# Fewer expert weight blocks copied ahead to bf16, and the second norm's modulated copies split over two engines

### Which function is being tuned?

```python
def adaln_block(x, c, W):                       # x [4, 2048, 2048], 16 heads of 128
    sa, ca, ga, sb, cb, gb = split(silu(c) @ wmod)      # [4, 6, 1, 2048]
    h = layernorm(x) * (1 + ca) + sa
    x = x + ga * attention(h)                   # causal, then W_O
    h = layernorm(x) * (1 + cb) + sb
    scores = h @ gate_w.T                       # 8 experts, top 2, softmax over the two
    routed = sum over the two of w * expert(h)  # silu(h wg) * (h wu) @ wd, hidden 1024
    shared = silu(h @ sh_gate.T) * (h @ sh_up.T) @ sh_down.T    # hidden 2048
    return x + gb * (routed + sigmoid(h @ se_gate_w.T) * shared)
```

### Which lines change?

Three things are changed. (1) Of each expert's 8 chunks of the hidden dimension only the first 6 are copied to bf16 (84 blocks, not 112); copies are issued in heads 0 to 11, which takes up all 84 at 7 a head, and no remainder is issued behind a head. The gate and up blocks of chunks 6 and 7 are loaded into the ring from float32. (2) In c_c the second half of the modulated copies of a token block goes to ScalarE instead of VectorE. (3) sh_half alternates between its two PSUM banks and two of the banks that the experts' down projection uses.

```diff
@@ -250,7 +250,7 @@
     d_x1 = nc.dram_tensor("x1d", [LC, 128, D], F32)
     d_tab = nc.dram_tensor("tab", [NE * 1024, 16], I32)
     d_y = nc.dram_tensor("yd", [NE * 1024, D], F32)
-    d_wb = nc.dram_tensor("wbf", [NE - 1, 2 * HC, 128, DC * 128], BF16)
+    d_wb = nc.dram_tensor("wbf", [NE - 1, 12, 128, DC * 128], BF16)
     d_out = nc.dram_tensor("out", [LC, 128, D], F32, kind="ExternalOutput")
 
     es = ExitStack()
@@ -856,11 +857,15 @@
                     [n2_t[l], sc_free[half]] if k == 0 else (), inc=(k == 7))
             for k in range(8):
                 dc = half * 8 + k
-                sc_free[half] = h2_ev[l] = P.op(V, lambda v, dc=dc, k=k, half=half: v.tensor_scalar(
-                    h2[:, h0 + dc * 128:h0 + (dc + 1) * 128],
-                    sc_bf[:, half * 1024 + k * 128:half * 1024 + (k + 1) * 128],
-                    modc[:, 48 + dc:49 + dc], modc[:, 32 + dc:33 + dc], ALU.mult, ALU.add),
-                    [tp, mod_done[15], mod_done[19], pe_att, act_att] if k == 0 else ())
+                dst = h2[:, h0 + dc * 128:h0 + (dc + 1) * 128]
+                src = sc_bf[:, half * 1024 + k * 128:half * 1024 + (k + 1) * 128]
+                w = [tp, mod_done[15], mod_done[19], pe_att, act_att] if k == 0 else ()
+                if half == 0:
+                    sc_free[0] = h2_ev[l] = P.op(V, lambda v, dc=dc, dst=dst, src=src: v.tensor_scalar(
+                        dst, src, modc[:, 48 + dc:49 + dc], modc[:, 32 + dc:33 + dc], ALU.mult, ALU.add), w)
+                else:
+                    sc_free[1] = h2_es[l] = P.op(S, lambda s, dc=dc, dst=dst, src=src: s.activation(
+                        dst, src, AF.Identity, scale=modc[:, 48 + dc:49 + dc], bias=modc[:, 32 + dc:33 + dc]), w)
         n2_free[l % 2] = tp
 
     def c_d(l):
@@ -868,11 +873,13 @@
             trf_tok[0] = P.op(T, lambda t, dc=dc: t.matmul(
                 trf[:, l * 9:l * 9 + 9], h2[:, l * 2048 + dc * 128:l * 2048 + (dc + 1) * 128],
                 gsew[:, dc * 9:dc * 9 + 9], start=(dc == 0), stop=(dc == DC - 1)),
-                [h2_ev[l], tr_free[0]] if dc == 0 else (), inc=(dc == DC - 1))
-
-
-
-    casts = [(e, hc, w) for e in range(1, NE) for hc in range(HC) for w in range(2)]
+                [h2_ev[l], h2_es[l], tr_free[0]] if dc == 0 else (), inc=(dc == DC - 1))
+
+
+
+
+    NCAST = 6
+    casts = [(e, hc, w) for e in range(1, NE) for hc in range(NCAST) for w in range(2)]
     s_cast = [DSem(P, f"s_cast{e}") for e in range(1, NE)]
     cast_t = {}
 
@@ -930,11 +937,11 @@
                 if h == NH - 1 and it[1:] == (3, 3):
                     fill.add(slot15b())
             fill.pull(total * w / GAPS)
-            if h < 14 and it[0] == "T" and it[1:] != (0, 0):
+            if h < 12 and it[0] == "T" and it[1:] != (0, 0):
                 cast_some(1 if it[1] < 3 or it[2] % 2 == 0 else 0)
         if h < NH - 1:
             fill.drain()
-        if h == 13:
+        if h == 11:
             cast_some(len(casts))
     pe_att = (P.sem[T], P.cnt[T])
     act_att = (P.sem[S], P.cnt[S])
@@ -960,7 +967,7 @@
             usrc += [d_shg[i, :, :], d_shu[i, :, :]]
         else:
             for hc in range(HC):
-                if i == 0:
+                if i == 0 or hc >= NCAST:
                     usrc += [d_wg[i, hc, :, :], d_wu[i, hc, :, :]]
                 else:
                     uwait[len(usrc) - 4] = uwait[len(usrc) - 3] = [cast_t[i]]
@@ -970,23 +977,31 @@
     ring2.want(usrc[0:4])
 
     gu_free = [sc_free[2], sc_free[3]]
+    dn = [pj[:, 0:512], pj[:, 512:1024], pz[:, :]]
+    dn_free = []
+    sh_n = [0]
+    sh_act = [None]
 
     def sh_half(c, half, bufs):
+
+        first = sh_n[0] % 2 == 0
+        sh_n[0] += 1
+        ps = [sc[:, 1024:1536], sc[:, 1536:2048]] if first else dn[0:2]
+        fr = gu_free if first else dn_free
         for w in range(2):
             buf, ld = bufs[w]
             for dc in range(DC):
                 tm = P.op(T, lambda t, dc=dc, buf=buf, w=w: t.matmul(
-                    sc[:, 1024 + w * 512:1536 + w * 512], buf[:, dc * 128:(dc + 1) * 128],
+                    ps[w], buf[:, dc * 128:(dc + 1) * 128],
                     bass.AP(h2, half * 4 * 2048 + dc * 128, [[LC * 2048, 128], [2048, 4], [1, 128]]),
                     start=(dc == 0), stop=(dc == DC - 1)),
-                    [ld, gu_free[w]] + [h2_ev[half * 4 + k] for k in range(4)] if dc == 0 else (),
+                    [ld, fr[w]] + [x[half * 4 + k] for k in range(4) for x in (h2_ev, h2_es)] if dc == 0 else (),
                     inc=(dc == DC - 1))
             dst = acts[:, c * 1024 + half * 512:c * 1024 + (half + 1) * 512]
             if w == 0:
-                gu_free[0] = t_si = P.op(S, lambda s, dst=dst: s.activation(dst, sc[:, 1024:1536], AF.Silu),
-                                         [tm] + acts_free)
+                fr[0] = t_si = P.op(S, lambda s, dst=dst, ps=ps: s.activation(dst, ps[0], AF.Silu), [tm] + acts_free)
             else:
-                gu_free[1] = P.op(V, lambda v, dst=dst: v.tensor_mul(dst, dst, sc[:, 1536:2048]), [tm, t_si])
+                fr[1] = sh_act[0] = P.op(V, lambda v, dst=dst, ps=ps: v.tensor_mul(dst, dst, ps[1]), [tm, t_si])
         return tm
 
     def sh_all(c):
@@ -1009,6 +1024,7 @@
         ring2.free.append([o_last[(0, min(3, (i - 4) // 4))]])
     ring2.want(usrc[4:], uwait)
     acts_free = [o_last[(0, 3)]]
+    dn_free.extend([pj_free[0], pj_free[1], pz_free[0]])
     b01 = [ring2.get() for _ in range(4)]
     sh_half(0, 1, b01[0:2])
     c_c(1)
@@ -1143,8 +1159,6 @@
     s_y = [DSem(P, f"s_y{i}") for i in range(3)]
     yp_free = [o_last[(0, 3)]] * 3
     y_rot = [0]
-    dn = [pj[:, 0:512], pj[:, 512:1024], pz[:, :]]
-    dn_free = [pj_free[0], pj_free[1], pz_free[0]]
     dn_wait = [pz_free[1]]
     dn_rot = [0]
     y_all = {}
@@ -1350,7 +1364,7 @@
                 tm = P.op(T, lambda t, c=c, r=r, l=l, cs=cs: t.matmul(
                     pd[r], acts[:, c * 1024 + l * 128:c * 1024 + (l + 1) * 128], sb[c][0][:, cs],
                     start=(c == 0), stop=(c == 15)),
-                    [sb[c][1]] + ([pd_free[r], gu_free[1]] if c == 0 else []), inc=(c == 15))
+                    [sb[c][1]] + ([pd_free[r], sh_act[0]] if c == 0 else []), inc=(c == 15))
             pd_free[r] = a = P.op(V, lambda v, r=r, l=l, g1=g1, cs=cs: v.scalar_tensor_tensor(
                 g1[:, cs], pd[r], sg[:, l:l + 1], g1[:, cs], ALU.mult, ALU.add), [tm, rt, t_sg])
             a = P.op(V, lambda v, g1=g1, cs=cs: v.tensor_mul(g1[:, cs], g1[:, cs], gb_b[:, cs]), [a] + gbd)
```

More of the change, by code:

```diff
@@ L836, in build_nc @@
     h2_ev = {}
+    h2_es = {}
     trf_tok = [None]
```

### What did one profiled run look like?

The page is one execution under the profiler, slowest core; times in us unless marked ns, Lnnn a source line. Parts: engine busy times, 40 slices in busy tenths (PEclk is TensorE's granted clock), DMA queues, the critical chain, the costliest instruction groups (busy, mean ns, idle before and its releaser), DMA issues.

```text
span 2177.0 us, 30371 instructions; the slowest of 8 cores (2156.4 to 2177.0 us)
## 1 busy us (share of the span) xinstructions
PE 1904.2 (87%) x11971; PEld 1109.3 (51%) x11971; DVE 773.2 (36%) x1445; ACT 454.6 (21%) x692; POOL 330.1 (15%) x577
## 2 busy tenths in 40 slices
PE   2459899999999999993737888999999999999698
PEld 1225556666666666661413444556556556655243
DVE  3532344444444444442514662111111111110077
ACT  2331322222232222220201111010111111111011
POOL 1110110111111111111200013222212211211121
PEclk9678888999999999996859999999999999999899
DMA  9996489999999999999998466889889999989976
GB/s 215 229 207 99 68 108 142 118 135 128 141 130 130 137 132 133 135 131 131 131 156 190 154 162 113 152 196 201 244 205 232 243 228 232 220 246 184 227 262 250
DMA packets 84946, 374.39 MB, mean 172 GB/s; under 512 B 14144, under 2 KB 14784, under 8 KB 74816
## 3 DMA queue, kind: packets, MB, share of 16 engines
q0 software_dynamic: 67520, 296.03, 80.0%
q1 hardware_dynamic: 17280, 76.34, 10.3%
HBM read 539.61 MB, written 101.32 MB: 294 GB/s over the span
## 4 chain that ended last, share of the span: by engine, by line
PE 72%; DMA 12%; DVE 8%; issue 3%; another core or an unknown queue 2%; ACT 2%; POOL 0%; DVEq 0%; SPq 0%; ACTq 0%; POOLq 0%
PE sc L1159 12%; PE sc L978 10%; PE pj L598 10%; PE pj L564 9%; PE pj L580 5%; PE pj L1183 5%; DMA rA<-wmod 4%; PE pj L816 4%; PE pj L419 3%; PE sc L666 3%; PE pz L738 3%; DMA gy<-yd,slots 3%; PE pz L1183 2%; DMA xl<-ximg 2%
## 5 line engine op out<-in xcount | busy, mean ns | idle before, releaser
L1159 PE MATMUL sc<-xgT,rD 128*128 128x320 bf16 x2048 | 281.0, 300 | 1.3 <-DVE xgT L1131 1.3
L564 PE MATMUL pj<-hT,rA 128*128 128x512 bf16 x1024 | 247.7, 394 | 6.4 <-DVE hT L541 2.8
L598 PE MATMUL pj<-wv,hT 128*128 128x256 bf16 x2048 | 251.6, 278 | 0.0
L676 ACT ACTIVATE pb<-sc,negm 128x2048 bf16<-128x2048 f32 (+7 forms) x128 | 155.4, 1218 | 445.5 <-DVE negm L673 210.0
L1159 PEld LDWEIGHTS sc<-xgT,rD 128*128 128x128 bf16 x2048 | 200.9, 98 | 81.2 <-issue 1.4
L673 DVE TENSOR_REDUCE negm<-sc 128x1 f32<-128x2048 f32 (+7 forms) x128 | 169.2, 1353 | 195.2 <-PE sc L669 190.7
L978 PE MATMUL sc<-h,rD 128*128 128x512 bf16 x1024 | 227.1, 384 | 10.9 <-ACT acts L986 7.1
L598 PEld LDWEIGHTS pj<-wv,hT 128*128 128x128 bf16 x2048 | 200.4, 100 | 29.4 <-issue 1.2
L816 PE MATMUL pj<-wo,zp 128*128 128x512 bf16 x512 | 125.6, 402 | 56.2 <-DMA wo<-wo 45.4
L722 DVE COPY pt<-trf 128x1024 bf16<-128x1024 bf16 (+1 forms) x160 | 102.0, 637 | 192.3 <-PE trf L714 192.3
L978 PEld LDWEIGHTS sc<-h,rD 128*128 128x128 bf16 x1024 | 100.1, 99 | 132.5 <-issue 16.8
(11 more groups left out here) (134 smaller groups left out, 2032.8 us busy)
## 6 DMA issues: line engine op xcount, KB each, us to landing
rD<-wbf POOLq DMA_DIRECT2D x112, 512.0 KB, 13.8
rA<-wmod POOLq DMA_DIRECT2D x96, 512.0 KB, 24.8
rD<-wd POOLq DMA_DIRECT2D x64, 512.0 KB, 15.9
wbf<-wg POOLq DMA_DIRECT2D x56, 512.0 KB, 34.5
wbf<-wu POOLq DMA_DIRECT2D x56, 512.0 KB, 34.3
xl<-ximg SPq DMA_DIRECT2D x16, 1024.0 KB, 11.4
yd<-yp SPq DMA_DIRECT2D x32, 512.0 KB, 8.5
rA<-wk POOLq DMA_DIRECT2D x16, 512.0 KB, 19.5
```

The source lines that it names most:

```text
L564: tm = P.op(T, lambda t, dc=dc, b=b, q=q: t.matmul(pj[:, b * 512:(b + 1) * 512], buf[:, dc * 128:(dc + 1) * 128], hT[:, dc * 2048 + q * 51 ...
L598: tm = P.op(T, lambda t, dc=dc, b=b, k=k, c0=c0: t.matmul(pj[:, b * 512 + k * 256:b * 512 + (k + 1) * 256], hT[:, c0:c0 + 128], wvb[i][dc ...
L676: ex = P.op(S, lambda s: s.activation(pb[i][:, p0:p0 + n], sc[:, c0:c0 + n], AF.Exp, bias=negm[:, l:l + 1], accum_out=lsum[:, l:l + 1]), [ ...
L1159: tm = P.op(T, lambda t, dc=dc, buf=buf, w=w: t.matmul(sc[:, 1024 + w * 512:1024 + w * 512 + CAP], buf[:, dc * 128:(dc + 1) * 128], xT[:, ...
```

### How long did it take before?

| | |
|---|---|
| time, median of 3 runs | 2188.47 us (2170.3 to 2200.26) |
| the profiled execution: time, span of its slowest core (7) | 2178.58 us, 2177.0 us |
| spans of the 8 cores | 2156.4 to 2177.0 us |
| granted TensorE clock, core 7 | 0.928 of full |
| PE busy, DVE busy, ACT busy, POOL busy | 87%, 36%, 21%, 15% of the span |
| GpSimd's DMA queue (q0) | 67520 packets, 296.03 MB, 80.0% of 16 engines' span |
| copies to the bf16 tensor | 112 of 512 KB written, 34.5 and 34.3 us from issue to landing |
| loads from it | 112 of 512 KB, 13.8 us from issue to landing |
| idle PE before W_O's matmuls (L816) | 56.2 us, of it 45.4 us on the loads of wo |
| idle PE before the modulation's matmuls (L419) | 55.2 us, of it 48.1 us on the loads of wmod |

### What happened to the run time?

Run time went down by 3.7%.

The change made the kernel faster: the ratio of the times is 0.9634 (95% interval 0.9546 to 0.9721), about 80 us. The profiled execution took 2101.92 us with a span of 2100.4 us on its slowest core (3); two more took 2105.09 and 2106.31 us.

A forecast was written before the change was run, and what follows sets the result against it. The prediction took the DMA queue to bound heads 13 to 15 and PE the expert stage, with DMA busy 0.95 there too. Sum: 2188 - 38 - 42 - 8 - 9 - 4 + 8 = 2095 us, range 2065 to 2135.

The forecast's parts named there:

- the stall on the modulation weights: Heads 13 to 15: the wmod load no longer queues behind copies; 38 us off.
- the alternating banks: Shared part, at its start: alternating banks give perhaps 4 us.
- the float32 blocks: Expert stage: seven experts load 4 blocks each as float32, down weights may come a little late; 8 us added.
- The wait for W_O: Before the output projection: wo starts right after K and Q of head 15; 42 us off.
- the slow clock behind both stalls: Stalls on wmod and wo: the clock, 0.81 over 80 us, gives back perhaps 8 us more.
- The split norm: Norm: 8 of 16 copies leave VectorE; TensorE waits some 1.5 us a block, so six blocks give 9 us.
- 1.2 us more of DMA time for a float32 block: Expert stage: estimated extra DMA time of each float32 block, 4.7 us an expert.
- the rival that the stage becomes bound by DMA: Experts: 28 float32 blocks cost 3.8 us each (106 us), wo wait stays; about 2256 us; slower by over 2%: 0.02.
- 5% of 76 us, 3.8 us, is free: Expert stage: DMA busy 0.95, so 3.8 us an expert is free against 4.7 us of extra float32 loading.

The follow-up runs named there:

- second trace of the changed kernel: The changed kernel run again without edits, beside the kernel before and the run with 14 unused copies: ratio 0.9656 to the kernel before, span 2106.3 us.

### Why was the prediction right?

The forecast was 2095 us with a range of 2065 to 2135, from 2188 us; the kernel takes about 2105 us, 0.9634 of before. Direction and mechanism held. Three terms of the sum were off in size: the stall on the modulation weights gave less than forecast, the alternating banks gave more, and the float32 blocks cost more. That the sum came within 10 us is in part luck, since the banks' stage gave 10 us more than forecast and the float32 blocks cost 12 us more, which nearly cancel.

The main cause is the order of the GpSimd DMA queue ahead of the output projection. Copies that nobody needed for hundreds of microseconds stood before loads that TensorE was waiting for. Two sets of 14 copies are gone from there, and each place was filled again by itself. With 14 unused copies put back behind head 13, the stretch from head 15's last K matmul to the first matmul of the output projection took 71.8 us instead of 44.3 and the output projection 158.6 instead of 140: some 46 us. With the same 84 copies moved from heads 0 to 11 to heads 2 to 13, the part up to that K matmul took 1033 us instead of 1000 to 1013, and TensorE waited 50 to 54 us for the modulation weights on cores 4 to 7 instead of 13 to 20.

The wait for the modulation weights in head 13: the forecast took 38 us off. The part up to head 15's last K matmul is 29 us shorter in the first trace of the changed kernel and 17 us in the second; the move of the copies to heads 2 to 13 cost it 20 to 33 us. The 39.8 us that the term was read from was a piece of a chain on core 7, in which TensorE still worked for 6.3 us. TensorE's own waits for these weights, 880 to 1200 us, before (core 7) and changed (core 3), were 33.7 and 5.3 us (us in total, times, longest):

```profile
PE pj L419 <- DMA rA<-wmod: 33.7, 4, 24.5
```

```profile
PE pj L419 <- DMA rA<-wmod: 5.3, 2, 2.7
```

The wait for W_O: the forecast took 42 us off, and 8 us more for the slow clock behind both stalls. The stretch ahead of the output projection and the projection itself lost 26 and 29 us, of which 11 belong to the norm; that leaves 44 us with its share of the clock. This held.

The split norm: the forecast was 9 us, six blocks at 1.5 us. Measured with the split norm and the alternating banks alone the output projection took 157.7 us instead of 169.1, 11 us, and a block 15.13 us instead of 17.15. TensorE's work was left as the limit, as forecast.

The alternating banks: the forecast was 4 us; the stage between the output projection and the experts, where they act, is 14 us shorter (115.4 to 101.6 us, and 101.5 us without the new plan of copies). This term was mis-sized, because only the start of the stage was counted. Before, each gate and up pair waited for ScalarE and VectorE to empty the one pair of banks, while these engines also had the norm of token blocks 1 and 0 and the routing to do. TensorE's waits between the first shared matmul and the first expert, before, core 3 (us in total, times, longest):

```profile
PE sc L978 <- ACT acts L986: 13.6, 3, 6.5
PE sc L978 <- DVE h L859: 3.8, 1, 3.8
```

and of the changed kernel, same core and stage:

```profile
PE sc L994 <- ACT h L867: 2.8, 1, 2.8
```

The 13.6 us are waits for a bank to be emptied and are gone; the waits for the norm fell by 1.0 us only. No run had the banks without the split norm, so how the 14 us divide between the two is read from these waits and not shown by an experiment. On core 7 of the kernel before the bank waits were 7.1 us.

The float32 blocks in the expert stage: the forecast was 8 us, the measured loss 20 us (583.1 to 603.0 us). It is wholly the float32 loads: with chunks 6 and 7 read as bf16 the stage took 583.8 us, and only one core still waited for the down weights, 0.7 us. The forecast's 1.2 us more of DMA time for a float32 block agrees with the traces: 512 KB take 3.0 us at the 174 GB/s of float32 loads and 1.9 us at the 275 GB/s with bf16 blocks among them (windows below). Its price for the rival that the stage becomes bound by DMA, 3.8 us a block, stands in no row; these windows give 3.0. The step that failed is "5% of 76 us, 3.8 us, is free". A share of 0.95 over an expert is an average of two parts, 48 us at 1.02 to 1.05 and 28 us at 0.77 to 0.84. These windows are one expert of the kernel before (core 7): three with the gate and up matmuls, two with the down projection, one with the shared chunk.

```profile
1643.00:1655.00 12.00, 12.00 (x89) 8.58 (x88) 1.66 (x3) 1.31 (x3) 3.51 (x7) 1.00 1.02 275
1655.00:1667.00 12.00, 12.00 (x91) 8.66 (x89) 1.47 (x3) 0.87 (x2) 2.92 (x6) 1.00 1.05 174
1667.00:1679.00 12.00, 11.19 (x83) 7.88 (x81) 1.46 (x3) 1.31 (x3) 2.98 (x6) 1.00 1.03 173
1679.00:1691.00 12.00, 12.00 (x65) 5.77 (x65) 2.29 (x6) 2.99 (x5) 0.19 (x1) 1.00 1.03 248
1691.00:1705.00 14.00, 14.00 (x78) 6.91 (x76) 3.44 (x9) 3.56 (x6) 0.00 (x0) 1.00 0.84 272
1705.00:1719.00 14.00, 14.00 (x67) 6.38 (x67) 1.13 (x2) 1.78 (x3) 7.03 (x11) 1.00 0.77 239
```

And one expert of the changed kernel (core 3), from its third window on:

```profile
1728.00:1740.00 12.00, 11.19 (x82) 7.82 (x81) 1.46 (x3) 1.27 (x3) 3.17 (x6) 1.00 1.05 149
1740.00:1752.00 12.00, 8.36 (x35) 3.39 (x34) 1.15 (x3) 1.47 (x3) 0.00 (x0) 0.86 1.02 217
1752.00:1768.00 16.00, 16.00 (x92) 7.89 (x90) 3.46 (x10) 4.49 (x8) 0.00 (x0) 1.00 0.85 304
1768.00:1786.00 18.00, 18.00 (x87) 8.37 (x86) 2.37 (x6) 2.38 (x4) 7.09 (x11) 1.00 0.78 212
```

While buffers are given back one by one in the gate and up matmuls the queue is full (1.02 to 1.05), and it still is in the first window of the down projection. Then it runs at 0.77 to 0.85, because all 17 buffers are held until the last matmul of the down projection: GpSimd issued no load for 26.5 us and then eight at once (GpSimd, core 7, before: start, length, what, in brackets its wait).

```profile
1705.72 4.16 POOL L154 DMA_DIRECT2D rD<-wbf  x8 [26.54 <-PE sc L1125]
```

That slack can't be used for a down weight that is needed when the down projection begins. In the changed kernel the full stretch still holds at 1740 to 1752 us, TensorE is busy 8.36 of 12 us, and the clock falls to 0.86 behind the waits. The free share in the second part was there before and after; it bought nothing. On core 3 the loss adds up: 24.9 us of waiting for the down weights and 8 us by which their matmuls are slower (127.0 against 118.7 us) make 33 us, and its expert stage grew by 32 us.

How large the loss is differs between cores: four cores (0, 2, 5, 6) take 595 to 599 us for the experts and four (1, 3, 4, 7) 607 to 616 us, with 9 to 11 and 18 to 25 us of waiting for the down weights. This is one core of each kind in every pair of neighbours (0 and 1, 2 and 3, 4 and 5, 6 and 7). In the five traces of kernels with float32 blocks it is so for 18 of 20 pairs, with 595 to 603 us on one side and 607 to 621 us on the other. Which of the two is the slow one changes: in the second trace of the changed kernel the slow cores are 0, 3, 4 and 7. So it isn't a core's own work that decides. What does was not tried.

### What carries over to other kernels?

On a queue that serves in order, work done ahead of time is free only as long as no urgent load comes behind it: place the copies where the queue has drained by the next load that an engine waits for, and don't issue a remainder in front of such a load. Here fewer copies were the price of it, and that price was 20 us in the experts; whether all 112 copies could have gone into heads 0 to 11 was not tried. A mean DMA share just under 1 says nothing about room: read it in windows around the load that is needed next, since slack that falls while all buffers are held can't be spent. When one accumulator pair is emptied by engines that also do other work, look at the whole stage's waits before pricing a second pair.

### What did the runs show of the hardware?

A block that is float32 in DRAM and bf16 on chip costs its float32 bytes. With the DMA engines full (1.05) the kernel before moved 174 GB/s of bf16 in the stretch of down weights, that is 348 GB/s read, and 275 GB/s in the stretch that held bf16 blocks too. A 512 KB block at 174 GB/s is 3.0 us. The Trainium skill (DMA: Bandwidth & Descriptors, section "Where 436 GB/s comes from") puts the limit of HBM reads for one core at about 358 GB/s; the 348 GB/s of this trace agree with it.

Seven copies and six loads mixed, in 53 us of heads 12 and 13, ran at 132 GB/s with the engines at 1.01. That is 4.0 us for 512 KB on average, against 3.0 us for loads alone, so by this estimate a copy back to DRAM is dearer than a load. In kernel time the 14 added copies made the first matmul on W_O 28 us later and the projection 18 us longer, 3.3 us for each copy.

A wait is seen twice in the time, since the granted clock is lower around it. Over 41 us of a wait in head 13, with the copies in heads 2 to 13, it was 0.58 with DMA at 1.01. In the experts the matmuls behind 11 waits of at most 4.6 us (core 3) took 395 ns on average instead of 379, which is 8 us (127.0 - 118.7) on top of the 24.9 us waited.
